# Two attention layers on one Trainium2 core: the causal mask moves from TensorE matmuls to the VectorE maximum, values get a new layout in HBM, a wait on ones moves

### What is the reference?

```python
def _L0_attn_ref(x, ...):
    q, k, v = (heads of x @ w.T + b)            # (4, 16, 1024, 16)
    q, k = apply_rope(q), apply_rope(k)
    probs = jax.nn.softmax(jnp.einsum('bqhd,bkhd->bhqk', q, k) * Dh ** -0.5, axis=-1)
    return jnp.einsum('bhqk,bkhd->bqhd', probs, v)...reshape(B, S, D) @ out_w.T + out_b

def _attention(x, Wq, Wk, Wv, Wo):              # in _L0_ffn_ref
    scores = jnp.einsum('bqhd,bkhd->bhqk', q, k) / np.sqrt(HD)
    scores = jnp.where(tril, scores, finfo.min)
    return jnp.einsum('bhqk,bkhd->bqhd', softmax(scores), v)...reshape(b, s, d) @ Wo.T

x = x + _layernorm(_L0_attn_ref(_layernorm(x), ...))
x = x + _layernorm(_L0_ffn_ref(_layernorm(x), ...))    # attention modulates the gate by tanh(attn @ A)
```

### Which lines change?

- In the causal layer the ring gets no mask matmuls. VectorE takes a head's maximum with one `tensor_tensor_reduce`, which adds a triangle (`tri`, bf16 in SBUF, zero but for its last 128 columns) to the scores in PSUM, writes them back and reduces with max. It is one instruction per head and query tile; before, one `tensor_reduce` took all the heads of a ring tile.
- In `s_ps` the four heads' diagonal 128 by 128 blocks of one key tile are now one bank, with two mask matmuls for the whole bank (256 and 512 columns, the mask broadcast over the heads), put ahead of the scores. The columns right of the diagonal become banks of their own.
- Values are stored to HBM in the layout of their SBUF tile, one DMA per half where there were four; a group's load is two DMAs where it was one.
- The DMA of ones into the second k tile is issued after the loads of groups 2 and 3, and TensorE waits for it ahead of group 2 and not at the start. The wait for the masks moves to the first projection stage.

```diff
--- before.py
+++ after.py
@@ -61,7 +61,7 @@
 AHEAD = 2
 LN_EPS, RMS_EPS = 1e-5, 1e-6
 MOD_SCALE = 0.1
-MASKED = -1e30
+MASKED, LOWEST = -1e30, -3e38
 
 
 class Program:
@@ -86,15 +86,13 @@
 
         p.q_scr = [nc.dram_tensor(f"q_scr{n}", (2, B * D, S), F32, kind="Internal").ap() for n in range(2)]
         p.k_scr = [nc.dram_tensor(f"k_scr{n}", (2, B * D, S), F32, kind="Internal").ap() for n in range(2)]
-        p.v_scr = [nc.dram_tensor(f"v_scr{n}", (GROUPS, S, GH * VW), F32, kind="Internal").ap() for n in range(2)]
+        p.v_scr = [nc.dram_tensor(f"v_scr{n}", (B * HALVES, P, CT * H * VW), F32, kind="Internal").ap() for n in range(2)]
         p.att_scr = [nc.dram_tensor(f"att_scr{n}", (GROUPS, S, GD), F32, kind="Internal").ap() for n in range(2)]
         p.u_scr = nc.dram_tensor("u_scr", (B * S, D), F32, kind="Internal").ap()
         p.zT_scr = nc.dram_tensor("zT_scr", (D, B * S), F32, kind="Internal").ap()
         p.ident = p.sb("ident", [P, P])
-        p.ident_bf = p.sb("ident_bf", [P, P], BF16)
-        p.causal = p.sb("causal", [P, 2, P], BF16)
         p.pick = p.sb("pick", [P, 2, P], BF16)
-        p.masks = [p.sb(f"mask{n}", [P, 2, P], BF16) for n in range(2)]
+        p.mask = p.sb("mask", [P, 2, P], BF16)
         p.ones = p.sb("ones", [2, P])
         p.eps = p.sb("eps", [P, 2])
         p.x_all = p.sb("x_all", [P, B * ST, D])
...
@@ -152,17 +153,15 @@
             for m in (p.ident, p.ident_bf):
                 nc.gpsimd.affine_select(out=m[:], in_=m[:], compare_op=ALU.not_equal, fill=1.0, base=0,
                                         pattern=[[-1, P]], channel_multiplier=1).then_inc(shaped, 1)
-            for form, step in ((0, -1), (1, 1)):
-                nc.gpsimd.affine_select(out=p.causal[:, form, :], in_=p.causal[:, form, :], compare_op=ALU.is_ge, fill=MASKED, base=0,
-                                        pattern=[[step, P]], channel_multiplier=-step).then_inc(shaped, 1)
-            pool.wait_ge(shaped, 4)
+            nc.gpsimd.affine_select(out=p.causal[:], in_=p.causal[:], compare_op=ALU.is_ge, fill=MASKED, base=0,
+                                    pattern=[[1, P]], channel_multiplier=-1).then_inc(shaped, 1)
+            pool.wait_ge(shaped, 3)
             set_ones(p, pool, p.ks[0], p.ones_in)
             for j in range(2):
                 for half in range(2):
                     to, of = slice(j * HALF, (j + 1) * HALF), slice(half * HALF, (half + 1) * HALF)
                     pool.dma_start(p.pick[to, half, :], p.ident_bf[of, :]).then_inc(p.masks_in, 16)
-                    for form in range(2):
-                        pool.dma_start(p.masks[form][to, half, :], p.causal[of, form, :]).then_inc(p.masks_in, 16)
+                    pool.dma_start(p.mask[to, half, :], p.causal[of, :]).then_inc(p.masks_in, 16)
 
 
 def set_ones(p, eng, k, done):
@@ -197,16 +196,14 @@
 
 
 def load_v(p, sp, layer, g):
-    s = g % VSETS
-    sp.dma_start(p.va[s][:].rearrange("p t h c -> p t (h c)"),
-                 p.v_scr[layer][g, :, :].rearrange("(t p) c -> p t c", p=P)).then_inc(p.v_in[layer][s], 16)
+    s, (b, hg) = g % VSETS, divmod(g, NG)
+    for h in range(HALVES):
+        sp.dma_start(p.va[s][:, h * CT:(h + 1) * CT, :, :].rearrange("p t h c -> p t (h c)"),
+                     p.v_scr[layer][b * HALVES + h].rearrange("p (t n) -> p t n", t=CT)[:, :, hg * GH * VW:(hg + 1) * GH * VW]).then_inc(p.v_in[layer][s], 16)
 
 
 def store_v(sp, scr, b, h, vout, stored):
-
-    for hg in range(NG):
-        sp.dma_start(scr[bass.ds(b * NG + hg, 1), h * CH:(h + 1) * CH, :].rearrange("o (t p) c -> p (o t) c", p=P),
-                     vout[:, :, hg * GH:(hg + 1) * GH, :].rearrange("p t h c -> p t (h c)")).then_inc(stored, 16)
+    sp.dma_start(scr[bass.ds(b * HALVES + h, 1), :, :].rearrange("o p n -> p (o n)"), vout[:].rearrange("p t h c -> p (t h c)")).then_inc(stored, 16)
 
 
 def project_rope(p):
...
@@ -513,10 +511,12 @@
         o_sb = [sb(f"o{c}", [P, CH]) for c in range(HALVES)]
         rden = [sb(f"rden{c}", [P, CT * GH]) for c in range(HALVES)]
         o_out = [sb(f"oout{c}", [P, CT * GH, HD]) for c in range(HALVES)]
+        tri = sb("tri", [P, S], BF16) if causal else None
         ring = [p.ps(f"a{layer}_ring{j}", [P, 2, CH], ctx) for j in range(2)]
         s_ps = [p.ps(f"a{layer}_s{j}", [P, CH], ctx) for j in range(3)]
         o_ps = p.ps(f"a{layer}_o_ps", [P, CH], ctx)
 
+        tri_made = sem("tri_made")
         ring_full, ring_free = sem("ring_full"), sem("ring_free")
         neg_hi_done, neg_in = sem("neg_hi_done"), [sem(f"neg_in{c}") for c in range(HALVES)]
         s_full, exp_done, pv_done = sem("s_full"), sem("exp_done"), sem("pv_done")
@@ -540,9 +540,22 @@
             return max(kt * P - c * CH, 0) if causal else 0
 
 
+        def place_of(i, width):
+            n = heads_a_bank(width)
+            return i // n * CH + i % n * width
+
+
+
         def pieces_of(kt, c):
-            n = heads_a_bank(CH - first_q(kt, c))
-            return [(kt, h, n) for h in range(0, GH, n)]
+            lo = first_q(kt, c)
+            out = []
+            if causal and c * CH + lo == kt * P:
+                out.append((kt, 0, GH, lo, lo + P))
+                lo += P
+            if lo < CH:
+                n = heads_a_bank(CH - lo)
+                out += [(kt, h, n, lo, CH) for h in range(0, GH, n)]
+            return out
 
 
         def units_of(c):
@@ -624,9 +637,9 @@
                     sp.dma_start(att_scr[g, c * CH:(c + 1) * CH, :].rearrange("(t p) c -> p t c", p=P),
                                  o_out[c][:].rearrange("p (t h) c -> p t (h c)", h=GH)).then_inc(stored[c], 16)
 
-                set_ones(p, sp, ks[1], ones_in)
                 for g in range(2, SLOTS):
                     load_qk(p, sp, layer, g, qs[g // 2], ks[g // 2])
+                set_ones(p, sp, ks[1], ones_in)
                 place_max(0, 0)
                 for g in range(GROUPS):
                     place_max(g, 1)
@@ -650,19 +663,24 @@
 
             @block.gpsimd
             def _(pool):
+                if causal:
+                    nc.gpsimd.memset(tri[:], 0.0).then_inc(tri_made, 1)
+                    pool.wait_ge(tri_made, 1)
+                    nc.gpsimd.affine_select(out=tri[:, S - P:S], in_=tri[:, S - P:S], compare_op=ALU.is_ge, fill=MASKED, base=0,
+                                            pattern=[[-1, P]], channel_multiplier=1).then_inc(tri_made, 1)
                 behind.prepare(pool)
 
             @block.scalar
             def _(act):
                 def exps(g, c, kt):
-                    j, lo = step_number[g, c, kt], first_q(kt, c)
+                    j = step_number[g, c, kt]
                     if j >= 2:
                         act.wait_ge(pv_done, j - 1)
                     for piece in pieces_of(kt, c):
-                        _, h, heads = piece
+                        _, h, heads, lo, hi = piece
                         n = piece_number[g, c, piece]
                         act.wait_ge(s_full, n + 1)
-                        nc.scalar.activation(probs[j % 2][:, h:h + heads, lo:CH], s_ps[n % SB][:, 0:heads * (CH - lo)].rearrange("p (n w) -> p n w", n=heads),
+                        nc.scalar.activation(probs[j % 2][:, h:h + heads, lo:hi], s_ps[n % SB][:, 0:heads * (hi - lo)].rearrange("p (n w) -> p n w", n=heads),
                                              ACT.Exp, scale=SCALE).then_inc(exp_done, 1)
 
                 def copy_o(g, c):
@@ -683,6 +701,13 @@
                     ps, out = ring[number % 2], row_max[g % 2][:, c, h:h + heads, t]
                     width = (qt + 1) * P if causal else S
                     dve.wait_ge(ring_full, number + 1)
+                    if causal:
+                        for i in range(heads):
+                            at = place_of(i, width)
+                            scores = ps[:].rearrange("p b c -> p (b c)")[:, at:at + width]
+                            last = nc.vector.tensor_tensor_reduce(scores, scores, tri[:, S - width:S], 1.0, LOWEST, ALU.add, ALU.max, out[:, i:i + 1])
+                        last.then_inc(ring_free, 1)
+                        return
                     if width > CH:
                         scores = ps[:].rearrange("p b c -> p (b c)")[:, 0:width]
                     elif heads * width == 2 * CH:
@@ -723,6 +748,8 @@
                     else:
                         divide(*rest, number)
 
+                if causal:
+                    dve.wait_ge(tri_made, 2)
                 for entry in first_ring:
                     take(0, -1, entry)
                 for g, c in halves:
@@ -733,20 +760,18 @@
 
             @block.tensor
             def _(pe):
-                def mask(ps, base, form, last):
-
-                    for half in range(2):
-                        cols = slice(half * HALF, P) if form == 0 else slice(0, (half + 1) * HALF)
-                        rows = slice(base, base + HALF)
```

(65 more changed lines are left out.)

### Where does the old version spend its time?

How to read it: one execution, slowest core, us unless ns; L and a number is a source line. 1 busy time by engine, 2 the same in 40 slices (tenths; PEclk the granted TensorE clock), 3 DMA queues, 4 the chain that set the end, 5 groups by cost and what they waited for, 6 DMA issues and landing times. The chain is left out here.

```text
span 2184.8 us, 32454 instructions
## 1 busy us (share of the span) xinstructions
PE 1889.8 (86%) x12440; PEld 1075.2 (49%) x12440; DVE 1366.5 (63%) x1848; ACT 1083.7 (50%) x2034; POOL 291.4 (13%) x256
## 2 busy tenths in 40 slices
PE   4892888888888888896982999999999998999998
PEld 4771333333333333334551555555555553788887
DVE  4873888888888888833771566766666660333333
ACT  1120377777777777773331155555555553333432
POOL 4332000000000000001110460000000000343442
PEclk9995699999999999997996589997889895999999
DMA  5579033345333342001889545473453301111210
GB/s 187 182 189 176 14 47 45 45 63 81 50 47 45 45 61 40 16 9 47 256 242 226 86 76 71 63 106 48 57 76 53 52 17 46 35 43 38 77 39 20
DMA packets 204921, 170.28 MB, mean 78 GB/s; under 512 B 78520, under 2 KB 164360, under 8 KB 204792
## 3 DMA queue, kind: packets, MB, share of 16 engines
q1 hardware_dynamic: 200664, 160.61, 38.1%
q0 software_dynamic: 2192, 5.40, 1.0%
q10 hardware_dynamic: 1936, 2.50, 0.4%
HBM read 95.71 MB, written 71.30 MB: 76 GB/s over the span
## 5 line engine op out<-in xcount | busy, mean ns | idle before, releaser
L694 DVE TENSOR_REDUCE a_rmax<-a_ring 128x1 f32<-128x1024 f32 (+6 forms) x864 | 961.8, 1143 | 375.9 <-PE a_ring L741 233.6
L665 ACT ACTIVATE a_p<-a_s 128x512 f32<-128x512 f32 (+1 forms) x1632 | 848.6, 594 | 548.8 <-PE a_s L781 325.8
L808 PE MATMUL a_o_ps<-a_p,v 128*32 128x512 f32 (+3 forms) x3584 | 464.2, 592 | 0.0
L760 PE MATMUL a_ring<-k,q 48*128 48x512 f32 (+3 forms) x896 | 371.2, 489 | 103.5 <-DMA a_k<-ones 76.3
L781 PE MATMUL a_s<-a_q,a_k 50*128 50x512 f32 (+3 forms) x896 | 344.3, 454 | 26.5 <-ACT a_p L665 26.5
L781 PE MATMUL a_s<-q,k 50*128 50x512 f32 (+3 forms) x896 | 343.3, 453 | 25.3 <-ACT a_p L665 25.3
L760 PE MATMUL a_ring<-a_k,a_q 48*128 48x512 f32 (+3 forms) x896 | 334.4, 445 | 25.7 <-DVE a_rmax L694 24.8
L781 PEld LDWEIGHTS a_s<-a_q,a_k 50*128 50x128 f32 x896 | 162.5, 195 | 258.7 <-ACT a_p L665 176.8
L781 PEld LDWEIGHTS a_s<-q,k 50*128 50x128 f32 x896 | 162.0, 194 | 248.8 <-ACT a_p L665 172.9
L760 PEld LDWEIGHTS a_ring<-k,q 48*128 48x128 f32 x896 | 169.7, 214 | 137.7 <-issue 77.7
L760 PEld LDWEIGHTS a_ring<-a_k,a_q 48*128 48x128 f32 x896 | 151.7, 190 | 36.9 <-DVE a_rmax L694 34.8
(11 more groups left out here) (175 smaller groups left out, 2374.9 us busy)
## 6 DMA issues: line engine op xcount, KB each, us to landing
v<-v_scr SPq DMA_DIRECT2D x32, 512.0 KB, 13.5
q<-q_scr SPq DMA_DIRECT2D x96, 128.0 KB, 7.2
k<-k_scr SPq DMA_DIRECT2D x48, 256.0 KB, 9.1
a_q<-q_scr SPq DMA_DIRECT2D x96, 128.0 KB, 7.4
a_k<-k_scr SPq DMA_DIRECT2D x48, 256.0 KB, 9.4
v_scr<-r_v SPq DMA_DIRECT2D x32, 256.0 KB, 3.2
q_scr<-r_parts SPq DMA_DIRECT2D x16, 512.0 KB, 2.8
k_scr<-r_parts SPq DMA_DIRECT2D x16, 512.0 KB, 2.9
```

The costliest lines, as they stand in the source:

```text
L665: nc.scalar.activation(probs[j % 2][:, h:h + heads, lo:CH], s_ps[n % SB][:, 0:heads * (CH - lo)].rearrange("p (n w) -> p n w", n=heads), A ...
L694: nc.vector.tensor_reduce(out, scores, AX.X, ALU.max).then_inc(ring_free, 1)
L760: last = nc.tensor.matmul(ps[:, bank, at:at + hi - lo], q[rows, qt // CT, h + i, qt % CT * P:(qt % CT + 1) * P], k[rows, h + i, lo:hi], st ...
L808: last = nc.tensor.matmul(o_ps[h * VW:(h + 1) * VW, lo:CH], va[g % VSETS][:, kt, h, :], probs[j % 2][:, h, lo:CH], start=kt == 0, stop=kt ...
```

### What were the times without the change?

| | before |
|---|---|
| time, median of 3 runs | 2185.58 us (2185.11 to 2192.06) |
| profiled execution: time, span | 2186.6 us, 2184.8 us |
| PE busy | 1889.8 us (86%), 12440 matmuls |
| DVE busy | 1366.5 us (63%) |
| ACT busy | 1083.7 us (50%) |
| granted TensorE clock, mean of the span | 0.913 of full speed |
| attention 1, first matmul to last, read from the trace | about 1204 to 1790 us |
| PE idle before its first ring matmuls, released by the DMA of the ones, both attention layers together | 76.3 us |
| mask matmuls in attention 1 (ring; s_ps) | 1024; 1024 |

### Did it help?

Change in run time: +3.5%.

The change makes the kernel slower: 2260.58 us (median of four runs, 2251.88 to 2263.78) against 2185.35 us before, a ratio of 1.035 with a 95% interval of 1.0285 to 1.0415.

What follows compares the result with a forecast made beforehand. The prediction took TensorE to bound the causal stage at a clock of 0.87. Savings of 23 + 16 + 56 + 10 less 40 gave 65 us, taken as 75 with some exposed loads covered: 2110 us, range 2060 to 2160.

Steps and rivals of the forecast that it cites:

- a fixed clock: Causal stage: TensorE bounds it, busy 522.9 of 550 us in its bulk, at a granted clock of 0.87.
- 50 us more for VectorE: Causal stage: 512 VectorE instructions instead of 352 add 50 us, to about 410 of 550, still hidden.
- sum of 65 us: Whole kernel: 23 + 16 + 56 + 10 - 40 = 65 us saved, taken as 75 with some exposed loads covered.
- The work removed: Causal stage, TensorE: ring masks 56 us and other scores' masks 10 us less, 384 added score matmuls 40 us back.
- the prediction had put 56: Ring of the causal stage: 512 pairs of mask matmuls go, about 0.11 us each, 56 us saved.
- The narrow score matmuls: Cut diagonal: 384 more score matmuls, weight loads of 0.205 us perhaps half open, 40 us lost.
- the masks that they go with: Scores outside the ring: masks go from 512 narrow pairs to 128 wide ones, 10 us saved.
- The starts of the attention stages: Both attention stages' starts, where TensorE stands still about 38 us: 23 us saved on the ones, 16 on the stores.
- The ones: Start of each attention stage: 11.6 us between issue of the ones and first matmul removed, 23 us together.
- The wider store: Start of each attention stage: stores of values in larger pieces save 8 us each, 16 us together.
- The rival that was named: VectorE's fused instruction at half the reduction's rate: 720 us in all, kernel about 2290 us; chance of slower 0.10.

### Why was the prediction wrong?

**The main cause.** The prediction was 2110 us, and the kernel took 2261. The change made TensorE's ring matmuls wait longer for VectorE, 41.7 us in the causal stage instead of 18.9, and where one group of heads gives way to the next, TensorE's granted clock fell after such waits from 2.4 to 1.2 GHz and stayed there for much of the next group. In the causal stage the mean clock went from 0.84 to 0.65 of full speed and the stage from 635 to 739 us, although it holds 1408 matmuls less. Two things made the waits:

- *The order of issue*, shown by a run that changes it alone. The diagonal blocks' masks were counted as 768 columns in the interleaving of TensorE's two streams, so that ring matmuls, which wait for VectorE to free a buffer, stood in the in-order stream ahead of scores that could have run. The diagonal in banks of its own, with the ring as before, took 2242 us at a clock of 0.72; with the masks counted as nothing and no other edit, 2154 us at 0.84.
- *VectorE's lateness, with less TensorE work beside it.* One fused instruction per head, with its read-out, gives a ring buffer back later than one reduction per buffer; VectorE's busy time in the stage went from 390 to 427 us. That lateness alone can bring the clock down: 512 small copies in front of the old reductions, with TensorE's work unchanged, added 31 us of VectorE time and 67 us to the kernel (2161 to 2228), at a clock of 0.74. The fused instruction itself, with TensorE's work unchanged, was milder: 2188 us. With the ring's mask matmuls taken away too it took 2230, though taking them away beside the old reductions did no harm (2151 us). That a TensorE with less to do comes to its waits earlier, and so waits longer, fits these times, but no run shows it by itself.

**The step that failed** is that the path to the end was TensorE's work at a fixed clock. The prediction took the clock as 0.87 before and after, wrote 50 us more for VectorE and called it "still hidden", since VectorE had 550 us and needed 410. (Its own unit price, 160 more instructions at 0.2 us, gives 32; the trace shows 37.) Its sum of 65 us then had no term for the clock, and none for the order in which the two engines hand buffers to each other. VectorE was indeed idle for more than a third of the stage in every run. But 7 us more of TensorE's waits for it, in the run with the small copies, came with 65 us more of stage; the rest goes with the clock, 0.74 instead of 0.84.

**The work removed** was not the failing step. Length of the stage times its clock fell from 534 to 480 us, an estimate from those rows of 54 us at full clock (a rough one: the same product differs by 12 us between the two kernels above that hold the same instructions in another order); the prediction's terms on the causal stage add up to 26 (56 and 10 removed, 40 put back). But little of it could be had as time even where nothing else was added: with the ring's mask matmuls merely taken away (the maxima then lack the mask), the kernel took 2151 us instead of 2161, with intervals that overlap, where the prediction had put 56.

**The narrow score matmuls** were priced at 40 us for their open weight loads. In the run with the order mended they are all there, and the stage takes 629 us against 640 with the old banks. Together with the masks that they go with, forecast as a loss of 30 us, they cost nothing.

**The starts of the attention stages** were put at 39 us (23 for the ones, 16 for the stores). With only the values' layout and the moved waits changed, the kernel took 2160.8 us against 2178.3, 17 us less; the ring's first matmul came 26 us earlier in the causal stage (1177.8 instead of 1204.1 us), about 15 of them from the first attention stage (187.4 instead of 202.0). The ones were worth what was said: TensorE's standstill fell from 38.4 us to 27.1 in the causal stage and from 37.9 to 26.7 in the first, 22 to 23 us together. The wider store held the queue for 4.7 us instead of 11.2, but at most 4 of the 26 us are left for it, of the 16 that it was given; why it gained so little was not tested.

**The rival that was named**, a fused instruction at half the rate of the reduction, did not come: 1.24 us for 1024 columns against 1.23. The time came out on its side (2261 us, where it said about 2290) by another mechanism, so that this is no support for it.

That TensorE's own lost work lets the clock fall was a theory of mine on the way. As the cause by itself it fell: taking the ring's masks away alone did no harm, and repeating about 80 us of matmuls in the changed kernel made it slower (2336 us), at a clock of 0.70. Beside the fused maximum the lost work does count, by the 2188 and 2230 us above.

**What stays open.** How much of the 100 us between 2161 and 2261 us each half has in the presence of the other isn't settled: alone the diagonal in banks of its own costs 81 us, and the fused maximum without the ring's masks 69, so they don't add. Nor is it shown what makes a hole one after which the clock falls: in the kernel before, groups with a hole of 0.60 us kept the full clock. The whole change with the order mended was not tried.

The Trainium skill, "TensorE: Matmul & The Clock Gate", Part 1, says that the low clock is the default and that activity releases it. The trace agrees on the default: after standing still for 27.3 us TensorE ran the first 40 us of the changed kernel's causal stage at 0.50. On the release it shows more than that, since TensorE was busy 4.00 of 4.00 us at 0.50 in stretches that followed one another. The same part puts the penalty of the ramp, for modelling, at under 1% of a typical kernel's span. That is no measure of the loss here, where the clock fell anew in nearly every group and had a mean of 0.65 over a third of the kernel.

### What carries over to other kernels?

Before moving work from TensorE to an engine that "has room", look at where TensorE already waits for that engine, and at the granted clock around it: a busy share of six tenths hides waits of half a microsecond, and these can halve the speed of what comes after. When two streams are interleaved on one in-order engine, what is counted decides which matmul stands first: don't let a matmul that waits for another engine stand ahead of one that is ready. A change that removes work and lowers the clock is best judged by length times clock: it tells lost work from lost speed.

### What did the runs show of the hardware?

- The granted clock can fall after holes of less than 1 us, and is slow to return. In the changed kernel, where the longest wait of the ring for VectorE was 0.9 us, it fell once in nearly every group of 41 to 45 us, and the stretches at the low level were mostly 27 and 34 us long, with TensorE busy for 3.3 to 4.0 of every 4 us in those looked at. In the kernel before, groups that kept the full clock took 34.3 us, with a hole of 0.60 us in each, and one that was at the low level for most of its length 48.
- The low level can last under a full load: in the kernel before, TensorE was busy 28.0 of 28.0 us (1508 to 1536 us) at 0.50 throughout.
- Small instructions can weigh more than their own time. 512 copies of one column in front of the causal stage's reductions, 0.15 us each and partly overlapped, cost 67 us.
- Extra matmuls can be nearly free, and even a gain: 1024 masks put back into the changed kernel moved it by 8 us, within the noise, while the clock rose from 0.65 to 0.71; in the kernel with the fused maximum and the old banks, 2230 us without them, it took 2188 with them.
- VectorE's fused add and maximum, reading and writing PSUM with a bf16 operand in SBUF, runs at the pace of the plain reduction: 1241 against 1225 ns for 1024 columns. What it adds is a read-out of 142 ns for each head, which overlaps its neighbours.
